# A mixture-of-experts tower on one core: the router chain of each group of four batches runs in four steps instead of seven

### What does this kernel compute?

```python
h = tok_ref(x, ...)                       # embedding, layer norm with gamma, beta
h = h + attn_ref(_layernorm(h), ...)      # attn_ref: 8 heads, W_o, + its input, layer norm with gamma, beta
xt = _layernorm(h)                        # (h - m) / sqrt(v + eps), no gamma, no beta
logits1 = xt @ g1                         # 8 groups
v1, i1 = top_k(logits1, 2); w1 = softmax(v1)
logits2 = einsum('td,gde->tge', xt, g2)   # 8 experts in each group
v2, i2 = top_k(logits2, 2); w2 = softmax(v2)
y = relu(xt @ W1 + b1) @ W2 + b2          # for each expert
out = h + sum of y over the 4 picked experts, weighted by w1 * w2
```

### What was edited?

- The router steps now count from the step of the attention moments (`MOMENTS_AT`): hidden rows, transposes and copy +1, logits, second norm's numbers, first picks and the writing of the payload +2, second picks +3, ranks and placing +4. The pipeline runs 24 steps instead of 27.
- The logits are taken from the hidden rows `h`, not from the normed rows. The gate weights are centred once (`I - 1/D`, applied by a matmul in step 4), so the mean drops out; the scale `rstd` is positive and changes no order of the logits, so it is multiplied only into the difference of the best two before the softmax.
- The norm and the residual of the hidden rows of groups 0 and 1 leave GpSimd; ScalarE and VectorE do them for all four groups.
- GpSimd scales and norms the inputs of batches 4 to 7 before it scales those of 8 to 15; VectorE finishes the norm of 8 to 15 in step 3, not 2.
- Some waits share a semaphore, and a few waits are added that keep order between readers and writers.

```diff
...
     ROUTED = (4, 4, 4, 4)
     RC = len(ROUTED)
     FROM = [sum(ROUTED[:c]) for c in range(RC + 1)]
-    LATEST = B + 11
+    LATEST = B + 8
     MOMENTS_AT = (7, 11, 15, 19)
-    HIDDEN_AT = (8, 12, 16, 20)
-    BY_POOL = (0, 1)
     OUT_AFTER = 4
     PICKS = 4
     REGION = 2 * N
...
         wide = [sb(f"wide{i}", [P, CH, NE]) for i in range(2)]
         pick_vals = sb("pick_vals", [P, CH, 2, 4])
         pick_row = sb("pick_row", [P, 2, CH, PICKS], U32)
+        centering = wide[0][:].rearrange("p a e -> p (a e)")[:, 0:P]
         payload = experts[:, NE - LATE:NE, :].rearrange("p e w -> p (e w)")[:, 0:2 * CH * PICKS * ROWLEN].rearrange(
             "p (k q j w) -> p k q j w", k=2, q=CH, j=PICKS)
         b1_late = sb("b1_late", [P, LATE, FC])
...
 
             return pair_vals[:, FROM[c]:FROM[c + 1], 2 + k, :]
 
-        def moments_due(n):
-
-            return [c for c in range(RC) if MOMENTS_AT[c] == n]
-
         def due(n, after):
 
-            return [c for c in range(RC) if HIDDEN_AT[c] + after == n]
-
-        ROWS, FIRST, SECOND, RANKS, PLACES = 2, 3, 4, 5, 6
+            return [c for c in range(RC) if MOMENTS_AT[c] + after == n]
+
+        LN, ROWS, LOGITS, SENT, SECOND, RANKS = 1, 1, 2, 2, 3, 4
+        CENTRED_AT = 4
         PAIRS = B // 2
         IN_GROUPS = ((0, CH), (CH, 2 * CH), (2 * CH, B))
 
...
                            allow_small_or_imprecise_dtypes=True).then_inc(s("router_consts"), 1)
             nc.gpsimd.memset(ones_ne[:], 1.0).then_inc(s("router_consts"), 1)
             nc.gpsimd.memset(payload[:, :, :, :, D + 2:ROWLEN], 0.0).then_inc(s("router_consts"), 1)
+            nc.gpsimd.tensor_scalar(centering, ident[:], 1.0 / D, None, ALU.subtract).then_inc(s("router_consts"), 1)
             nc.gpsimd.memset(pad_rows[:], 0.0).then_inc(s("pad_rows_ready"), 1)
             pool.wait_ge(s("pad_rows_ready"), 1)
 
...
                              ).then_inc(s("v_zero"), 1)
             nc.gpsimd.memset(neg_max[:], 0.0).then_inc(s("v_zero"), 1)
 
-            for k in range(1, NCH):
+            def scaled_in(k):
                 hc = h[:, k * CH:(k + 1) * CH, :]
                 pool.wait_ge(s("tok_norm_in"), 32)
                 pool.wait_ge(s("emb_done"), CH * (k + 1))
...
                                         bet_a[:].unsqueeze(1).broadcast_to([P, CH, D]), ALU.add
                                         ).then_inc(s("beta_added"), 1)
 
-            def hidden(c):
-
-                n, rows = ROUTED[c], slice(FROM[c], FROM[c + 1])
-                pool.wait_ge(s("y_moments"), c + 1)
-                for q in range(n):
-                    nc.gpsimd.tensor_scalar(y[:, c % 2, q, :], y[:, c % 2, q, :], rstd_of[:, 0, q:q + 1],
-                                            shift[:, 0, q:q + 1], ALU.mult, ALU.add).then_inc(s("y_normed"), 1)
-                pool.wait_ge(s("y_normed"), FROM[c + 1])
-                nc.gpsimd.tensor_tensor(y[:, c % 2, 0:n, :], y[:, c % 2, 0:n, :],
-                                        gam_a[:].unsqueeze(1).broadcast_to([P, n, D]), ALU.mult).then_inc(s("y_scaled"), 1)
-                pool.wait_ge(s("y_scaled"), c + 1)
-                pool.wait_ge(s("beta_added"), c + 1)
-                nc.gpsimd.tensor_tensor(h[:, rows, :], h[:, rows, :], y[:, c % 2, 0:n, :], ALU.add
-                                        ).then_inc(s("h1_here"), 1)
-
             def dispatch(c):
                 pool.wait_ge(s("payload_ready"), 4 * (c + 1))
                 for q in range(ROUTED[c]):
...
                             payload[:, c % 2, q, j, :], None).then_inc(s(f"dispatched{c % 2}"), 16)
 
 
+            scaled_in(1)
             for b in range(CH, 2 * CH):
                 normed_in(b)
+            scaled_in(2)
+            scaled_in(3)
             add_beta(0)
-            for b in range(2 * CH, 3 * CH):
+            for b in range(2 * CH, B):
                 normed_in(b)
-            add_beta(1)
-            hidden(0)
-            for b in range(3 * CH, B):
-                normed_in(b)
+                if b == 3 * CH - 1:
+                    add_beta(1)
             add_beta(2)
             add_beta(3)
-            hidden(1)
             for c in range(RC):
                 dispatch(c)
 
...
                 pe.wait_ge(s("cx"), b + 1)
 
                 pe.wait_ge(s("nmT"), min(b + 3, B))
+                ge(pe, "cxT", b)
                 nc.tensor.transpose(OB[:, 128:256], cx[:, b % 2, :], ident[:]).then_inc(s("cxT_ps"), 1)
 
             def out_proj(b):
...
 
                 ge(pe, "slots_read", 2 * c)
                 ge(pe, "base", c)
+                pe.wait_ge(s("h1_here"), c + 1)
                 for q in range(ROUTED[c]):
-                    pe.wait_ge(s("xf"), FROM[c] + q + 1)
-                    ins = nc.tensor.transpose(RB[:, 128 * q:128 * q + 128], payload[:, c % 2, q, 0, 0:D], ident[:])
+                    ins = nc.tensor.transpose(RB[:, 128 * q:128 * q + 128], h[:, FROM[c] + q, :], ident[:])
                 ins.then_inc(s("xfT_ps"), 1)
 
+            def centred_weights():
+
+                pe.wait_ge(s("emb_done"), B)
+                pe.wait_ge(s("router_consts"), 9)
+                pe.wait_ge(s("g_in"), 16 * (2 + G))
+                nc.tensor.matmul(RB[:, 0:NR * E], centering, g12[:], start=True, stop=True).then_inc(s("wT"), 1)
+
             def router_logits(c):
-                pe.wait_ge(s("g_in"), 16 * (1 + G))
+                pe.wait_ge(s("w_T"), 6)
                 pe.wait_ge(s("xfT"), c + 1)
                 for q in range(ROUTED[c]):
                     ins = nc.tensor.matmul(RB[:, NR * E * q:NR * E * (q + 1)], xfT[:, q, :], g12[:], start=True,
...
                     scores_turned(n)
                 if 0 <= n - 1 < B:
                     context(n - 1)
-                for c in due(n, ROWS):
-                    router_logits(c)
                 if 0 <= n - 2 < B:
                     context_out(n - 2)
+                if n == CENTRED_AT:
+                    centred_weights()
+                for c in due(n, ROWS):
+                    router_rows(c)
 
             pe.wait_ge(s("emb_done"), CH)
             pair_turned(0).then_inc(s("xT_ps"), 1)
...
                 act.wait_ge(s("gap_exp"), 3 * c + 2)
                 nc.scalar.activation(w0, w0, ACT.Exp, scale=-1.0).then_inc(s("gap_exp"), 1)
 
+            def centred_copy():
+                act.wait_ge(s("wT"), 7)
+                nc.scalar.copy(g12[:], RB[:, 0:NR * E]).then_inc(s("w_T"), 1)
+
             def batch(n):
                 if n < B:
                     max_copy(n)
-                for c in due(n, ROWS):
-                    xfT_copy(c)
                 if n < B and n % 2 == 0:
                     values_turned_copy(n // 2)
                 elif n < B - 1 and n % 2 == 1:
                     queries_keys_copy((n + 1) // 2)
+                if n == 0:
+                    input_guess(*IN_GROUPS[1], 1, "h0")
+                for c in due(n, 0):
+                    first_guess(c, 0)
                 if n < B:
                     exps(n, 0)
                     exps(n, 1)
...
                 g, r = guess[:, k, 1, 0:n], rstd_of[:, k, 0:n]
                 dve.wait_ge(s("aggregated"), 2 * FROM[c] + (k + 1) * n)
                 dve.wait_ge(s("guessed"), 2 * c + k + 1)
+                if k == 1:
+                    ge(dve, "xf", FROM[c])
                 guessing.start()
                 guessing.then(V.scalar_tensor_tensor(r, spread_of[:, k, 0:n, 1], LN_EPS, g, ALU.add, ALU.mult))
                 guessing.then(V.scalar_tensor_tensor(r, r, -0.5, g, ALU.mult, ALU.mult))
...
                 n, rows = ROUTED[c], slice(FROM[c], FROM[c + 1])
                 dve.wait_ge(s("attn_norm_in"), 32)
                 dve.wait_ge(s("y_normed"), FROM[c + 1])
-                V.tensor_tensor(y[:, c % 2, 0:n, :], y[:, c % 2, 0:n, :], gam_a[:].unsqueeze(1).broadcast_to([P, n, D]),
-                                ALU.mult).then_inc(s("y_scaled"), 1)
-                dve.wait_ge(s("y_scaled"), c + 1)
+                guessing.then(V.tensor_tensor(y[:, c % 2, 0:n, :], y[:, c % 2, 0:n, :],
+                                              gam_a[:].unsqueeze(1).broadcast_to([P, n, D]), ALU.mult))
                 dve.wait_ge(s("beta_added"), -(-FROM[c + 1] // CH))
                 V.tensor_tensor(h[:, rows, :], h[:, rows, :], y[:, c % 2, 0:n, :], ALU.add).then_inc(s("h1_here"), 1)
 
...
                 def by_row(t):
                     return t[:, 0:n].rearrange("p (a r) -> p a r", r=NR)
 
-                V.tensor_tensor(pairs_of(1, c), by_row(top[1]), by_row(top[0]), ALU.subtract).then_inc(s("top_gap"), 1)
+                route.then(V.tensor_tensor(top[1][:, 0:n], top[1][:, 0:n], top[0][:, 0:n], ALU.subtract))
+                dve.wait_ge(s("h1_moments"), c + 1)
+                V.tensor_tensor(pairs_of(1, c), by_row(top[1]),
+                                rstd_of[:, 1, 0:m].unsqueeze(2).broadcast_to([P, m, NR]), ALU.mult
```

(65 more changed lines are left out.)

### What does the profiler show before the change?

The page is one execution under the profiler, slowest core; times in us unless marked ns, Lnnn a source line. Parts: engine busy times, 40 slices in busy tenths (PEclk is TensorE's granted clock), DMA queues, the critical chain, the costliest instruction groups (busy, mean ns, idle before and its releaser), DMA issues.

```text
span 430.3 us, 9466 instructions
## 1 busy us (share of the span) xinstructions
PE 285.3 (66%) x2467; PEld 235.2 (55%) x2468; DVE 248.4 (58%) x858; ACT 166.6 (39%) x484; POOL 223.8 (52%) x267
## 2 busy tenths in 40 slices
PE   5976698879777323032560899899999899896000
PEld 2744466556555211021350798799989898785000
DVE  5764334434956738157810487658778787675027
ACT  1343445456364242130111365446556565452000
POOL 6032500323406727647772277777777777777700
PEclk9985689979969755555555699979999999999555
DMA  4899920000001101101435855564333333321066
GB/s 58 231 352 350 351 91 2 2 2 2 2 0 41 51 13 50 50 26 50 133 113 172 241 132 118 130 144 98 87 91 75 97 85 95 71 55 25 0 250 238
DMA packets 57977, 44.87 MB, mean 104 GB/s; under 512 B 9101, under 2 KB 53737, under 8 KB 57945
## 3 DMA queue, kind: packets, MB, share of 16 engines
q1 hardware_dynamic: 45994, 31.89, 27.4%
q0 software_dynamic: 6144, 8.56, 6.5%
q10 hardware_dynamic: 5806, 4.02, 3.0%
HBM read 30.46 MB, written 18.16 MB: 113 GB/s over the span
## 4 chain that ended last, share of the span: by engine, by line
PE 35%; POOL 19%; issue 12%; DVE 11%; SPq 9%; DMA 7%; ACT 5%; POOLq 1%; DVEq 0%; ACTq 0%
POOL dispatched_rows L504 14%; PE scores L828 5%; PE context L838 4%; PE routed L838 4%; SPq L358 4%; SPq L352 3%; POOL expert_outputs L532 3%; PE scores L671 3%; PE scores L821 3%; DVE h L1568 2%; PE projected L828 2%; PE turned L828 2%; DMA expert_outputs<-stage_area 2%; PE scores L674 2%; DVE stage_area L1264 2%
## 5 line engine op out<-in xcount | busy, mean ns | idle before, releaser
L532 POOL DMA_INDIRECT expert_outputs<-stage_area x128 | 125.8, 983 | 54.6 <-issue 30.2
L504 POOL DMA_INDIRECT dispatched_rows<-experts,pick_row x64 | 63.9, 998 | 49.8 <-DVE experts L1419 31.2
L1108 ACT ACTIVATE stage_area<-scores,stage_area 128x128 f32<-128x128 f32 x128 | 46.9, 367 | 69.2 <-PE scores L828 68.3
L828 PE MATMUL scores<-stage_area 128*128 128x128 f32 x256 | 54.5, 296 | 0.0
L821 PE MATMUL scores<-ident,stage_area 128*128 128x128 f32 x128 | 37.7, 294 | 24.9 <-DMA stage_area<-dispatched_rows 19.0
L1101 ACT COPY stage_area<-experts 128x258 f32 x128 | 50.7, 398 | 8.3 <-DVE stage_area L1529 7.3
L1525 DVE COPY stage_area<-scores 128x128 f32<-128x128 f32 x128 | 36.1, 282 | 23.9 <-PE scores L821 23.7
L828 PEld LDWEIGHTS scores<-stage_area 128*128 128x128 f32 x256 | 41.8, 204 | 0.7
L838 PE MATMUL routed<-experts,stage_area 128*128 x256 | 40.4, 282 | 0.6 <-issue 0.2
L838 PE MATMUL context<-experts,stage_area 128*128 x256 | 40.4, 282 | 0.0
L838 PEld LDWEIGHTS routed<-experts,stage_area 128*128 128x128 f32 x256 | 34.5, 195 | 1.5 <-issue 1.5
(11 more groups left out here) (242 smaller groups left out, 543.7 us busy)
## 6 DMA issues: line engine op xcount, KB each, us to landing
experts<-in_L_ffn_W_dram SPq DMA_DIRECT2D x12, 1024.0 KB, 11.8
stage_area<-dispatched_rows SPq DMA_DIRECT2D x128, 66.0 KB
experts<-expert_outputs SPq DMA_DIRECT2D x4, 1024.0 KB, 9.1
dispatched_rows<-pad_rows SPq DMA_DIRECT2D x57, 66.0 KB
experts<-in_L_ffn_W_dram ACTq DMA_DIRECT2D x2, 1024.0 KB, 7.7
expert_outputs<-stage_area POOLq DMA_INDIRECT x128, 2.3
experts<-in_L_ffn_W_dram SPq DMA_DIRECT2D x2, 896.0 KB, 11.1
dispatched_rows<-experts,pick_row POOLq DMA_INDIRECT x64, 2.3
```

Of the source, the lines that this page charges most:

```text
L504: nc.gpsimd.indirect_dma_start(x_rows, bass.IndirectOffsetOnAxis(ap=pick_row[:, c % 2, q, j:j + 1], axis=0), payload[:, c % 2, q, j, :], N ...
L532: nc.gpsimd.indirect_dma_start(y_rows, bass.IndirectOffsetOnAxis(ap=x_t[:, r, D:D + 1].bitcast(U32), axis=0), y_t[:, r, :], None, bounds_c ...
L828: nc.tensor.matmul(h_bank[k][r % 2][:, 0:128], w1[:, k, :], xT_t[:, r % 2, :], start=True, stop=True).then_inc(s(f"h_ps{k}"), 1)
L1108: nc.scalar.activation(hT_t[:, r % 2, 0, :], h_bank[0][r % 2][:, 0:128], ACT.Relu, bias=w_now[:, r % W_BUFS, FF:FF + 1]).then_inc(s("hT0"), 1)
```

### How fast was the old version?

| what | value |
| --- | --- |
| time, median of 3 runs | 431.36 us (430.49 to 924.38) |
| the profiled execution, its time | 432.08 us |
| the profiled execution, its span | 430.3 us |
| granted TensorE clock, mean | 0.796 |
| TensorE busy | 285.3 us (66%) |
| VectorE busy | 248.4 us (58%) |
| ScalarE busy | 166.6 us (39%) |
| GpSimd busy | 223.8 us (52%) |
| `dispatched_rows` scatters, GpSimd | 64, 63.9 us busy, 49.8 us idle before them |
| their share of the chain that ended last | 14% of the span |
| `expert_outputs` scatters, GpSimd | 128, 125.8 us busy |

### What was predicted before the run?

The prediction took GpSimd's 64 row scatters, which everything after waits for, as the bound: last scatter at 107 + 63 × 1.29 + 5 = 193.3 us, 34.7 sooner, so 431.4 − 34.7 = 396.7; forecast 397 us, range 388 to 407.

### Did it help?

The kernel now needs 10.3% less time.

| | before | changed |
| --- | --- | --- |
| time, median | 431.53 us | 386.92 us (386.56 to 387.60) |
| span of the profiled execution | 430.3 us | 385.3 us |
| mean granted TensorE clock | 0.796 | 0.825 |
| first scatter of `dispatched_rows` | 131.33 us | 98.10 us |
| last scatter of `dispatched_rows` | 228.00 us | 183.36 us |

The ratio is 0.8975 (95% interval 0.8953 to 0.8998): 44.6 us less. One of the four runs of the kernel before took 924.38 us, which nothing on record explains; the other three took 430.49 to 431.70. The last row says where to look: what follows the last scatter is as long as before, and the last scatter comes 44.64 us earlier. All of the gain was made before it.

What follows compares the result with a forecast made beforehand.

Steps and rivals of the forecast that it cites:

- The holes between the scatters: GpSimd dispatch: holes of 7.87 and 7.33 us before the second and third sixteen scatters shrink, 5 us left, about 10 saved.
- the sum: Last scatter on GpSimd: 107 + 63 × 1.29 + 5 = 193.3 us instead of 228.0, 34.7 us sooner.
- The first scatter at 107 us: Start of GpSimd's dispatch: first scatter moves from batch 14 to batch 11, at 107 us, 24.3 us earlier.
- The added router work on VectorE lengthens those batches.: VectorE, attention batches before the first scatter: added router work makes them longer; no separate size given.
- The order of the input norms: Early attention pipeline: splitting the input norm removes most of a 4.23 us wait.
- The tail moves as it is: Expert phase after the last scatter: about 200 us, moves unchanged, router tables ending before it; 431.4 − 34.7 = 396.7 us.
- The way to slower: TensorE waits for VectorE's hidden rows and the copy; 16 attention batches grow 3 us each, 48 us: 440 us; slower 0.02.

### Why was the prediction wrong in size?

The forecast was 397 us, 388 to 407; measured were 386.92. The direction, the stage and the reading of the two holes held. How much sooner the first scatter of routed rows would leave did not, and with it fell a piece of mechanism: that router work added to VectorE would lengthen the steps of the attention pipeline.

**Main cause of the outcome.** The 64 scatters on GpSimd, which the expert phase waits for, end 44.64 us sooner (228.00 to 183.36 us). They start 33.2 us sooner, because the routing of the first group is finished in step 11 instead of step 14 of the attention pipeline and those steps come sooner and, between 7 and 11, run faster; the other 11.4 us come from the two holes between them, which shrink. The phase behind them is as long as it was (202.3 and 201.9 us). Four kernels show the parts: with the logits taken from the normed rows again, which costs two steps, the changed kernel took 403.4 us, 16.5 more; with the order of the input norms put back it took 395.5, 8.6 more; the old kernel with only ScalarE's payload writing, and so its wait for landed scatters, moved behind the routing work of the group before took 420.5 instead of 431.1 (416.5 to 423.3), and with only the hidden rows taken from GpSimd and ScalarE's guess moved forward 425.4. The four add up to 41 of the 44.6 us; as they were measured on two different kernels, that sum is no proof that nothing else is in it. The third of the three steps, won by ranks and placing in one step, was not tried alone.

**The holes between the scatters: right.** Two holes, 7.87 and 7.33 us in front of the second and the third sixteen scatters, were read as an order of waits on ScalarE, of which 5 us would stay. 3.68 us stayed, in front of the second sixteen. Writing the payload one step later in the old kernel, and nothing else, brought the holes to 3.02 and 0.40 us. From first to last the scatters took 85.26 us where the sum had 86.3.

**The first scatter at 107 us: the step that failed.** It left at 98.10, 33.2 us sooner instead of 24.3; that 8.9 us is nearly the whole miss of 10. Two terms were wrong, and a third was left out.

- "The added router work on VectorE lengthens those batches." On balance it did not: from step 7 to step 11 the time fell from 26.85 to 21.16 us while VectorE's busy time rose from 3.8 to 5.2 of 10 us to 6.8 to 9.4. I counted busy time on an engine that was idle for half of its time or more. What had made those steps long were waits inside a step, for ScalarE's guess of one over the root of a variance, which VectorE refines (2.97 us), and for GpSimd's hidden rows (2.53 us), and behind them a TensorE that idled and whose granted clock fell to 0.76. Taking GpSimd's rows out of the old kernel and shortening the wait for the guess, with every step left where it was, gave 4.2 us of the 5.7 and a clock of 1.00; the other 1.5 us were not isolated. The profile before had the number: VectorE was busy only 3.8 to 5.2 of 10 us in these steps, so there was room. The room is not endless: the step after, in which VectorE had no idle time left, took 7.10 us, against 4.94 for one almost without router work.
- The order of the input norms was booked at most of one 4.23 us wait on VectorE, and the maxima of step 3 came 8.35 us sooner, of which 0.87 stood already at step 0. There were more waits than that one: GpSimd scaled twelve batches before it normed batches 4 to 7, TensorE stood 3.59 us for them at 51.78 us, and ScalarE's guess for them stood behind the exponentials, for which VectorE waited 4.99 us at step 0. Putting the old order back on the three engines, and nothing else, cost 8.6 us.
- Left out was that ranks and placing now share a step: the first scatter leaves 7.30 us after the maxima of its step, not 3.58. These 3.7 us hid part of the miss; the maxima of step 11 came 13.8 us sooner. That the total was off by no more than 10 us is in this part luck.

**The tail moves as it is: right.** The expert phase of about 200 us was to follow the last scatter unchanged, and from there to the end it takes 201.9 us against 202.3. The router's tables are ready in time: the first pad rows are issued at 161.88 us and the last scatter leaves at 183.36.

**The way to slower: did not happen.** TensorE, waiting in every group for fresh hidden rows, was to lengthen each of the 16 batches by 3 us. Its transposes of these rows show no idle time before them in groups 0 and 1. In groups 2 and 3 they do:

```profile
124.13 1.06 PE L710 MATMUL routed<-ident,h 128*128 128x128 f32 x4 [0.61 <-DVE h L1329]
...
141.60 1.09 PE L710 MATMUL routed<-ident,h 128*128 128x128 f32 x4 [5.81 <-DVE h L1329]
```

By then GpSimd is busy with scatters, and from the second sixteen on they follow each other with 0.30 us between, those of group 3 too (the first at 164.08 us), so the 5.81 us cost nothing.

### What carries over to other kernels?

In a pipeline over batches, take up an answer from another engine one step after the question where you can: here a wait of VectorE inside a step made TensorE idle too, and the busy share of the engine that waits does not show it. Before you charge added work to a step, look whether the engine is idle in that step: idle time is room, and once it is used up (here at ranks and placing in one step, 7.10 us) more work does lengthen the step. And where a wait for a DMA's landing stands in program order ahead of what feeds the next DMAs, move it behind: that was one call moved by a step, and gave about 10 us here.

### What did the runs show of the hardware?

The granted clock of TensorE fell after short idle times. Before, between 86 and 96 us, TensorE was busy 7.73 of 10 us and the clock was 0.76 of full speed, that is a mix of its two levels, 1.2 and 2.4 GHz; the two pairs of 256-column matmuls of the projections (L625, L626), 0.60 us a pair at 78.25 us, took 1.22 and 1.06 us at 91.44 us, right after an idle time of 1.92 us:

```profile
78.25 0.60 PE L625 MATMUL projected<-stage_area,w_q 128*128 128x256 f32 x2
...
91.44 1.22 PE L625 MATMUL projected<-stage_area,w_q 128*128 128x256 f32 x2 [1.92 <-DVE y L1286]
```

In the old kernel without GpSimd's hidden rows and with the guess moved forward, the stretch stood at 1.00 with 8.11 us busy. How much of the 4.2 us won there is idle time and how much is clock was not separated.

VectorE is slowed by GpSimd. In the old kernel, two operations of VectorE with both inputs in SBUF, the on-chip memory, took 1.08 and 1.26 us while GpSimd worked on 512-element rows, first VectorE's timeline, then GpSimd's:

```profile
113.16 1.08 DVE L1344 TENSOR_TENSOR rt_a<-rest,top 128x288 bf16<-128x288 f32 x1
114.27 1.26 DVE L1345 TENSOR_TENSOR rt_b<-rt_a,descending 128x288 bf16<-128x288 bf16 x1
```

```profile
112.66 1.27 POOL L492 TENSOR_TENSOR y<-y,gam_a 128x512 f32<-128x512 f32 x1
114.00 1.37 POOL L496 TENSOR_TENSOR h<-h,y 128x512 f32<-128x512 f32 x1
```

The same two in the changed kernel, with GpSimd idle:

```profile
87.76 0.46 DVE L1344 TENSOR_TENSOR rt_a<-rest,top 128x288 bf16<-128x288 f32 x1
88.25 0.31 DVE L1345 TENSOR_TENSOR rt_b<-rt_a,descending 128x288 bf16<-128x288 bf16 x1
```

That is 1.57 us of one step, and the move of the hidden rows away from GpSimd removes it: in the old kernel with that move and the guess moved forward the two take 0.46 and 0.31 us, and with only the payload written later still 1.08 and 1.26. One such delay is left in the changed kernel: at 93.04 us, in the step of 7.10 us, an operation of 36 columns with both inputs in SBUF takes 0.97 us, 0.16 us in the next group, beside GpSimd's addition of beta from 91.47 to 93.96 us:

```profile
93.04 0.97 DVE L1385 TENSOR_TENSOR pair_vals<-pair_vals 128x36 f32<-128x36 f32 x1
```

Of the first two, each began during an operation of GpSimd and ended just after it: the first at 114.24 us, 0.31 after GpSimd's first, the second at 115.53 us, 0.16 after GpSimd's second. The Trainium skill, page "SBUF — State Buffer", section "SBUF: two separate sides", states that the two engines share a pair of SBUF ports as an exclusive lock, and that an operation of VectorE with two inputs in SBUF and a GpSimd operation that reads SBUF block each other for a whole instruction; by that rule, the trace agrees: both operations of VectorE ended only once the GpSimd operation in which they began had. In the records the first still overlaps GpSimd's second by 0.24 us, so the change from one to the other is not sharp in them.

The scatters themselves are steady: in the changed kernel most take 0.96 us (mean 0.994, the longest 1.61) with 0.30 us between them, beside an attention pipeline at full work (98 to 120 us) and beside none. In all six traces only holes make them much later, once they have begun.
